# Third layer of a graph network: the order of four row products, one stripe buffer more, and an earlier release

## The chip, the cores and the metric

The kernel runs on one core of a Trainium2 chip. The metric is the device time of one execution in microseconds (us). The core has TensorE (PE, matrix products into the PSUM memory), VectorE (DVE), ScalarE (ACT), GpSimd (POOL) and SyncE (SP), which here only issues DMAs; 16 DMA engines move data between the main memory and the on-chip memory SBUF.

## The reference

The input is x (8 graphs, 2048 nodes, 64 features) and for each graph a dense adjacency matrix of 2048 x 2048 float32, 16 MB. Four graph layers follow one another, each with a residual and a layer norm. Cut to what matters:

```python
x = layernorm(x + L0(x, adj))     # K = 0.5*(adj + adj.T) * sigmoid(U @ U.T), normed by degree; K @ x
x = layernorm(x + L1(x, adj))     # three times relu(adj @ (h @ W + b)), then (h @ Wout + bout) * mask
x = layernorm(x + L2(x, adj))     # below
x = layernorm(x + L3(x, adj))     # (adj @ x + x) @ weight + bias, row norm, batch norm over all graphs, relu

def L2(input, adj, weight, bias):
    support = einsum('bnf,fo->bno', input, weight)
    out = einsum('bmn,bmo->bno', adj, support)      # adj transposed times the features
    return out + bias
```

The third layer, L2, is the one whose order is changed. It needs adj by its rows: with a stripe of 128 rows m, the product of x's 128 rows (64 features) with the stripe's 2048 columns is added to a sum over the 16 stripes. The other layers use a transposed copy of the matrix, split in two half-precision parts and kept on the chip for the whole graph (`at`); layer 2 doesn't find its float32 rows there and reads all 16 MB of the graph again.

## The kernel before

A graph passes these stages on TensorE: layer 0, in 16 stripes that are loaded, transposed and stored as `at` (with the last layer of the graph before woven in); the message layers of layer 1 over `at`; the row products of layer 2; then the next graph. Graph 0 is written out by itself, graphs 1 to 7 are a loop (`Fori`) on every engine. Each engine runs its own list of instructions in order; semaphores connect them. The order of the list is written by hand.

The end of a graph, on TensorE (`layers_0_to_2`): the last aggregate of layer 1, `aggregate_part(b, 2, 3, lo, hi)`, is a sum over 16 tiles j with three matmuls each (48 in all). It is cut in pieces of 3, 3, 3, 3 and 4 tiles, and after each piece comes one row product: 0, 1, 2, 3, 4. After row product 1 comes projection 2 (`project(1, wouts, 2)`), after row product 4 projection 3. ScalarE must have rectified the aggregate's part before each. Projection 3 yields the second half of layer 1's result; VectorE adds, norms and writes x, and signals `e_x`. Row products 5 to 15 follow one another, product 8 waits for the second half of x. Then `project_halves(2, ...)` and 12 matmuls whose result nobody uses (`fill`). A row product is 8 matmuls of 128x64 weights and 512 columns in float32, and ends with a signal on `l2_used`.

The stripes' buffers (line 262 on). A stripe is 128 rows of 2048 float32, 1 MB in one DMA. Five homes are used in turn: 0 the ring of rows, 1 the ring of column blocks, 2 and 3 the two slots of `pair` (which hold layer 1's messages until the aggregates that read them are over), and 4 the two half-size buffers `xs32` and `y`, filled by two DMAs. `L2_HOME[i]` names the home of stripe i, `L2_BEFORE[i]` the product that must be over before SyncE may issue load i (the last one that read the same home). Where home 2, 3 or 4 is first taken, SyncE waits for the aggregates (`agg`) instead: load 3 for those of the second message layer, load 8 for the last aggregate.

SyncE (line 324 on, and the loop from line 359) issues loads 0 to 15 of a graph in that order, each behind its wait, then turns to the next graph: it waits until 14 of the 16 products are over (`b * T - 2`), and issues x into `y` (line 363), then four column blocks of 256 KB and two halves of a row stripe of 512 KB for stripe 0 of layer 0. The loads for stripe 1, whose row half goes to `ht`, wait for the last projection of the graph. All these DMAs are on SyncE's one queue.

`ht` (2048 columns, 128 partitions, float32) holds the transposed features: ScalarE writes rectified aggregates into it, projections 0 to 3 read it, and after the last row product ScalarE evacuates the sums into it.

POOL adds bias to x for layer 2 into `xs32` (line 1376). As `xs32` is part of home 4, it waits until the product that reads home 4 is over (product 2) and until x is written.

`l2_used` is set to 4 (`OPEN_L2`) before the first graph so that waits with a negative offset hold at once.

Of the kernel before, what the change touches and what calls it, by code (L numbers as in the profile page):

```python
# [32 lines left out]
B, N, C, H = 8, 2048, 64, 128  # L33
T = N // P
# [3 lines left out]
RING = 4  # L38
Q = N // W
# [4 lines left out]
LAYERS = 3  # L44
# [6 lines left out]
def build(nc, x_in, adj, mask_in, ut, wscale, w0, w1, w2, wout, l2w, l3w, b0, b1, b2, bout, l2b, l3b,  # L51
          gamma, beta, ident_in, fold_in, pick_in, out):
    ctx = ExitStack()
    with ctx:
# [6 lines left out]
        def sems(name, n):  # L61
            return [sem(f"{name}{i}") for i in range(n)]
# [10 lines left out]
        y = sb("y", [P, NC_])  # L73
        gate = sb("gate", [P, 2, W])
        rows = sb("rows", [P, 2, W])
        ht = sb("ht", [P, N])
# [16 lines left out]
        wouts = sb("wouts", [H, C])  # L93
# [22 lines left out]
        HC2 = N // 2  # L116
# [28 lines left out]
        deg_done = sem("deg_done")  # L145
        d_done = sem("d_done")
        v_done = sem("v_done")
        l2_in = sems("l2_in", RING + 1)
        l2_used = sem("l2_used")
        at_used = sem("at_used")  # L150
        prod = sem("prod")
# [1 line left out]
        proj = sem("proj")  # L153
# [7 lines left out]
        relu = sem("relu")  # L161
# [88 lines left out]
        def natural(e, h):  # L250
# [9 lines left out]
        row_flat = row_ring[:, :, :].rearrange("p q w -> p (q w)")  # L260
        col_flat = col_ring[:, :, :, :].rearrange("p q t c -> p (q t c)")
        L2_SLOTS = tuple((buf[:, 0:HC2], buf[:, HC2:N]) for buf in (row_flat, col_flat, k_slot[:, 0, :], k_slot[:, 1, :]))\
            + ((xs32, y[:, :]),)
        L2_HOME = (0, 1, 4, 2, 0, 1, 2, 0, 3, 1, 2, 0, 3, 1, 2, 3)
        L2_TURN = tuple(L2_HOME[:i].count(h) for i, h in enumerate(L2_HOME))
        L2_BEFORE = {4: 0, 5: 1, 6: 3, 7: 4, 9: 5, 10: 6, 11: 7, 12: 8, 13: 9, 14: 10, 15: 12}

        PRODS = KP

# [6 lines left out]
        def aggs(b, k, n):  # L276

            return b * AGGS + (KP + (k - 1) * Q if k else 0) + n
# [18 lines left out]

        OPEN = 1
        OPEN_K = 2
        OPEN_L2 = RING  # L300

        def start_at_one(eng, *opened):
            for s in opened:
# [6 lines left out]
        def _(sp):  # L310
# [12 lines left out]
            def l2_load(b, i):  # L323

                src = adj[bass.ds(b, 1), i * P:(i + 1) * P, :].rearrange("a p c -> p (a c)")
                home = L2_HOME[i]
                if home < RING:
                    whole = (row_flat, col_flat, k_slot[:, 0, :], k_slot[:, 1, :])[home]
                    sp.dma_start(whole, src).then_inc(l2_in[home], 16)
                else:  # L330
                    for g in range(2):
                        sp.dma_start(L2_SLOTS[home][g], src[:, g * HC2:(g + 1) * HC2]).then_inc(l2_in[home], 16)
# [25 lines left out]
            sp.dma_start(w0row, w0[C - 1, :].partition_broadcast(P)).then_inc(consts_in, 16)  # L358
            with sp.Fori(0, B) as b:

                sp.wait_ge(l2_used, b * T - 2 + OPEN_L2)
                sp.wait_ge(y_out, (b + 1) * 16)
                sp.dma_start(x0[:, :], x_in[bass.ds(b, 1), :, :].rearrange("a p n -> p (a n)")).then_inc(x_in_done, 16)
                for q in range(Q):
                    col_block(b, 0, q)
                    if q % 2 == 0:
                        row_half(b, 0, 0, q // 2)
                sp.wait_ge(proj, b * 2 * EPI + OPEN)
                sp.wait_ge(u_step, W0_STEP - 1)
                blocks(b, 1, 1, rows_wait=False)  # L370
                with sp.Fori(1, TP) as jj:
                    for s in range(2):
                        blocks(b, jj * 2 + s, s)

                for i in range(T):
                    if i < 2:
                        for q in range(Q):
                            sp.wait_ge((row_used, turned)[i][q], (b + 1) * T + OPEN)
                    elif i == 2:
                        sp.wait_ge(agg, aggs(b, 0, KP))  # L380
                        sp.wait_ge(y_out, (b + 2) * 16)
                    elif i == 3:
                        sp.wait_ge(agg, aggs(b, 1, Q))
                    elif i == 8:
                        sp.wait_ge(agg, aggs(b, 2, Q))
                    else:
                        sp.wait_ge(l2_used, b * T + L2_BEFORE[i] + 1 + OPEN_L2)
                    l2_load(b, i)
# [18 lines left out]
        def _(pe):  # L407
# [22 lines left out]
            def project(e, weights, c):  # L430

                for t in range(c * TQ, (c + 1) * TQ):
                    mm = nc.tensor.matmul(natural(e, t // HALF)[:, t % HALF, :], ht[:, t * P:(t + 1) * P],  # L433
                                          weights, start=True, stop=True)
                if c % 2:
                    mm.then_inc(proj, 1)
# [45 lines left out]
            def aggregate_part(b, k, c, lo, hi):  # L482

                for j in range(lo, hi):
                    mm = agg_step(b, k, c, j, start=(j == 0), stop=(j == T - 1))
                if hi == T:
                    mm.then_inc(agg, 1)
# [46 lines left out]
            def row_product(b, i):  # L534

                home = L2_HOME[i]
                if home < RING:
                    pe.wait_ge(l2_in[home], (b * L2_HOME.count(home) + L2_TURN[i] + 1) * 16)
                else:
                    pe.wait_ge(l2_in[home], (b + 1) * 32)  # L540
                for q in range(KP):
                    for g in range(2):
                        mm = nc.tensor.matmul(acc[g * C:(g + 1) * C, KP + q, :], x[:, i * C:(i + 1) * C],  # L543
                                              L2_SLOTS[home][g][:, q * W:(q + 1) * W], start=(i == 0), stop=(i == T - 1))
                    if i == T - 1 and q == 0:
                        mm.then_inc(prod, 1)
                mm.then_inc(l2_used, 1)
# [85 lines left out]
            def layers_0_to_2(b, with_y=False):  # L633
# [39 lines left out]
                    project(1, wouts[:, :], c)  # L673
                aggregate_part(b, 2, 2, HALF, T)

                for i, (lo, hi) in enumerate(((0, 3), (3, 6), (6, 9), (9, 12), (12, T))):
                    aggregate_part(b, 2, 3, lo, hi)
                    if i == 0:
                        pe.wait_ge(e_x, b * 2 * EPI + 2 + 1)
                    row_product(b, i)  # L680
                    if i in (1, 4):
                        c = 2 + i // 4
                        pe.wait_ge(relu, (b * LAYERS + 2) * Q + c + 1)
                        project(1, wouts[:, :], c)
                for i in range(5, T):
                    if i == HALF:
                        pe.wait_ge(e_x, b * 2 * EPI + 2 + 2)
# [645 lines left out]
        def _(pool):  # L1333
# [29 lines left out]
            def residual(b, e):  # L1363

                all_x = x[:, :].rearrange("p (t c) -> p t c", c=C)
                bias_e = over_tiles(cbias[:, e - 1, :], T, C)
                if e == 1:
                    pool.wait_ge(x_lo, b * 4 + 2 + OPEN)
                    nc.gpsimd.tensor_tensor(sq_tiles, bias_e, spread_mask(b), ALU.mult).then_inc(res_step, 1)
                    pool.wait_ge(res_step, b + 1)  # L1370
                    nc.gpsimd.tensor_tensor(x[:, :], x[:, :], sq, ALU.add).then_inc(res_done, 1)
                    pool.wait_ge(res_done, b * 2 + 1)
                else:
                    pool.wait_ge(e_x, b * 2 * EPI + 4)
                    pool.wait_ge(l2_used, b * T + 3 + OPEN_L2)
                    nc.gpsimd.tensor_tensor(xs32.rearrange("p (t c) -> p t c", c=C), all_x, bias_e, ALU.add)\  # L1376
                      .then_inc(res_done, 1)

# [102 lines left out]
```

## Time and profile before

| | us |
|---|---|
| median of 3 runs | 2464.05 (2462.31 to 2469.86) |
| the profiled execution | 2473.12 |
| its span in the profile | 2471.3 |

| engine | busy us | share of the span |
|---|---|---|
| PE | 2170.7 | 88% |
| DVE | 1299.2 | 53% |
| ACT | 946.7 | 38% |
| POOL | 607.9 | 25% |

The page gives for every engine the time in which it ran an instruction; matmuls overlap in the pipeline, so a busy PE isn't one at its peak. The granted TensorE clock was 0.966 of full speed on the mean. The DMA engines moved 431.58 MB, 175 GB/s over the span. In the 40 slices of the page the DMA rate goes through eight waves, one for each graph, from about 20 to about 320 GB/s: high in layer 0, low in layer 1, high again in layer 2. The time is periodic: a graph takes about 289 us (883.46 to 1172.93 between two turns of the loop in the chain of waits).

### The profile page before, as it was taken

What the parts mean: (1) busy time and instruction counts of PE and PEld (TensorE: products, weight loads), DVE (VectorE), ACT (ScalarE), POOL (GpSimd) and SP (SyncE); (2) the same over time, 40 slices, a digit from 0 to 9 for tenths busy, and PEclk for the clock granted to TensorE, in tenths of its full rate; (3) what the DMA queues carried; (4) which work ended last, traced back from release to release, by engine and by line L of the source; (5) the groups of instructions that cost most, each with busy time, mean ns of one, the idle gap of its engine ahead of it and who ended that gap; (6) DMA issues with size and microseconds to landing.
All of it is one profiled execution on the core that took longest, in us unless ns stands there. A gap on an engine that the chain in (4) does not pass through costs nothing.

```text
span 2471.3 us, 41602 instructions
## 1 busy us (share of the span) xinstructions
PE 2170.7 (88%) x12788; PEld 990.4 (40%) x12788; DVE 1299.2 (53%) x2629; ACT 946.7 (38%) x1959; POOL 607.9 (25%) x596
## 2 busy tenths in 40 slices
PE   4889899998999989998999989999899989999810
PEld 2345344443445334443444434453344534454300
DVE  6940188313972169511893139721695118921179
ACT  5830177102751057410771127510573117710111
POOL 2410044101440024200441014400242004410055
PEclk9999999999999999999999999999999999999955
DMA  8920688017951389216880179513891168801431
GB/s 225 322 87 18 250 276 275 26 52 286 303 177 43 138 279 305 79 43 245 268 287 27 51 290 300 177 43 148 280 308 64 43 249 277 274 26 51 179 144 68
DMA packets 336873, 431.58 MB, mean 175 GB/s; under 512 B 17138, under 2 KB 280308, under 8 KB 321268
## 3 DMA queue, kind: packets, MB, share of 16 engines
q1 hardware_dynamic: 334048, 420.31, 51.0%
q10 hardware_dynamic: 2708, 9.44, 1.2%
q8 instruction: 106, 1.74, 0.3%
q14 instruction: 11, 0.09, 0.0%
HBM read 417.11 MB, written 12.58 MB: 174 GB/s over the span
## 4 chain that ended last, share of the span: by engine, by line
PE 71%; DMA 11%; DVE 8%; issue 6%; ACT 2%; POOL 1%; SPq 0%; ACTq 0%; DVEq 0%; POOLq 0%
PE acc L523 13%; PE side L415 9%; PE acc L478 9%; PE acc L479 9%; PE acc L480 9%; PE acc L426 8%; DMA pair<-adj 7%; PE acc L543 5%; DMA col_ring<-adj 4%; PE side L418 3%; PE side L468 2%; DVE at L940 1%; PE side L448 1%; ACT gate L726 1%; PE side L433 1%
## 5 line engine op out<-in xcount | busy, mean ns | idle before, releaser
L1339 POOL TENSOR_TENSOR pair<-pair,gate 128x512 f32<-128x512 f32 x256 | 326.0, 1273 | 672.4 <-DVE pair L939 644.7
L415 PE MATMUL side<-ident,col_ring 128*128 128x128 f32 x2048 | 339.8, 289 | 101.5 <-DVE at L940 35.4
L523 PE MATMUL acc<-at,xs 128*64 128x512 f16 x3072 | 392.0, 395 | 26.4 <-DVE xs L1048 23.4
L478 PE MATMUL acc<-at,pair 128*128 128x512 f16 (+1 forms) x1024 | 388.5, 379 | 0.0
L480 PE MATMUL acc<-at,pair 128*128 128x512 f16 (+1 forms) x1024 | 388.1, 379 | 0.0
L479 PE MATMUL acc<-at,pair 128*128 128x512 f16 (+1 forms) x1024 | 388.1, 379 | 0.0
L723 ACT ACTIVATE at<-side 128x512 f32 (+1 forms) x512 | 305.9, 598 | 202.0 <-PE side L415 170.1
L415 PEld LDWEIGHTS side<-ident,col_ring 128*128 128x128 f32 x2048 | 218.6, 142 | 393.2 <-issue 204.1
L940 DVE TENSOR_TENSOR at<-side,at 128x512 f32 (+1 forms) x512 | 349.3, 682 | 0.0
L726 ACT ACTIVATE gate<-side 128x512 f32<-128x512 f32 x512 | 305.0, 596 | 0.1
L426 PE MATMUL acc<-pair,v 128*64 128x512 f32 x1024 | 273.1, 617 | 6.1 <-POOL v L1352 6.1
L523 PEld LDWEIGHTS acc<-at,xs 128*64 128x64 f16 x3072 | 159.7, 112 | 225.0 <-issue 88.5
L801 ACT ACTIVATE ht<-acc 128x512 f32<-128x512 f32 x64 | 38.2, 597 | 524.6 <-PE acc L480 524.6
L1088 DVE TENSOR_TENSOR rows<-side,bias 128x512 f32<-128x512 f32 x64 | 44.0, 688 | 368.2 <-PE side L468 368.2
L1376 POOL TENSOR_TENSOR xs<-x,cbias 128x1024 f32<-128x1024 f32 x8 | 18.8, 2350 | 766.9 <-DVE x L1036 766.9
L939 DVE TENSOR_TENSOR pair<-row_ring,side 128x512 f32<-128x512 f32 x256 | 175.3, 685 | 54.4 <-ACT at L723 40.0
L418 PE MATMUL side<-ur,ul 128*128 128x512 bf16 x512 | 197.5, 386 | 0.0
L991 DVE TENSOR_TENSOR rows<-side,mask 128x512 f32<-128x512 f32 x16 | 11.1, 691 | 340.1 <-PE side L433 340.1
L939 DVE TENSOR_TENSOR pair<-ht,side 128x512 f32<-128x512 f32 x256 | 175.2, 684 | 18.6 <-ACT at L723 14.4
L945 DVE SCALAR_TENSOR_TENSOR pair<-pair,gate 128x512 f32<-128x512 f32 x256 | 174.6, 682 | 0.0
L732 ACT ACTIVATE pair<-pair 128x512 f32<-128x512 f32 x256 | 162.1, 633 | 4.0 <-POOL pair L1339 4.0
L478 PEld LDWEIGHTS acc<-at,pair 128*128 128x128 f16 (+1 forms) x1024 | 101.0, 99 | 139.3 <-issue 28.8
(154 smaller groups left out, 2046.0 us busy)
## 6 DMA issues: line engine op xcount, KB each, us to landing
col_ring<-adj SPq DMA_DIRECT2D x512, 256.0 KB, 5.1
row_ring<-adj SPq DMA_DIRECT2D x128, 512.0 KB, 5.7
ht<-adj SPq DMA_DIRECT2D x128, 512.0 KB, 5.6
pair<-adj SPq DMA_DIRECT2D x56, 1024.0 KB, 6.8
row_ring<-adj SPq DMA_DIRECT2D x32, 1024.0 KB, 4.9
col_ring<-adj SPq DMA_DIRECT2D x32, 1024.0 KB, 7.0
y<-x_in SPq DMA_DIRECT2D x8, 512.0 KB, 4.3
xs<-adj SPq DMA_DIRECT2D x8, 512.0 KB, 3.8
```

The source lines that it names most:

```text
L415: mm = nc.tensor.transpose(turn[:, q % 2, t * P:(t + 1) * P], col_ring[:, q, t, :], ident[:, :])
L418: nc.tensor.matmul(uu[:, q % 2, :], ul[:, bass.ds(i * P, P)], ur[:, q * W:(q + 1) * W], start=True, stop=True).then_inc(uu_done[q], 1)
L426: mm = nc.tensor.matmul(acc[g * C:(g + 1) * C, q, :], v[:, s, :], k_slot[:, s, c:c + W], start=first, stop=last)
L478: nc.tensor.matmul(out_c, hi, at_q(0, j, c), start=start, stop=False)
L479: nc.tensor.matmul(out_c, hi, at_q(1, j, c), start=False, stop=False)
L480: return nc.tensor.matmul(out_c, lo, at_q(0, j, c), start=False, stop=stop)
L523: mm = nc.tensor.matmul(acc[g * C:(g + 1) * C, home, :], xs[:, i, part_ * C:(part_ + 1) * C], at[:, h, i, c:c + W], start=(first and n == ...
L723: nc.scalar.activation(at_q(0, i, q), turn[:, q % 2, :], ACT.Copy).then_inc(at_hi[q], 1)
L726: nc.scalar.activation(gate[:, q % 2, :], uu[:, q % 2, :], ACT.Sigmoid).then_inc(gated[q], 1)
L939: nc.vector.tensor_tensor(k, row_slot(s)[:, q * W:(q + 1) * W], turn[:, q % 2, :], ALU.add).then_inc(row_used[q], 1)
L940: nc.vector.tensor_tensor(at_q(1, i, q), turn[:, q % 2, :], at_q(0, i, q), ALU.subtract)\
L1339: nc.gpsimd.tensor_tensor(k, k, gate[:, 0, :], ALU.mult).then_inc(k_done[q], 1)
```

## The change

- On TensorE the last aggregate is cut in two pieces, of 4 and 12 tiles. Row products 0 to 3 stand between them, and projection 2 after them. Row product 4 follows the second piece, then projection 3.
- A sixth home, number 5, is the buffer of transposed features `ht`. Stripes 9 and 13 go there; load 9 waits until projection 3 has read `ht`. Home 4 is used twice (stripes 2 and 6), so TensorE waits for 32 more on its semaphore at each turn.
- The homes are dealt anew: the column ring is used by stripes 1 and 5 only, the row ring by 0, 4 and 10, slot 0 by 3, 7, 11 and 14, slot 1 by 8, 12 and 15. `L2_BEFORE` follows.
- SyncE waits for 11 products instead of 14 before it issues the next graph's x and first stripe. POOL waits for product 6 instead of 2 before it writes `xs32`. `l2_used` starts at 7.

```diff
--- before.py
+++ after.py
@@ -145,7 +145,7 @@
         deg_done = sem("deg_done")
         d_done = sem("d_done")
         v_done = sem("v_done")
-        l2_in = sems("l2_in", RING + 1)
+        l2_in = sems("l2_in", RING + 2)
         l2_used = sem("l2_used")
         at_used = sem("at_used")
         prod = sem("prod")
@@ -260,10 +260,10 @@
         row_flat = row_ring[:, :, :].rearrange("p q w -> p (q w)")
         col_flat = col_ring[:, :, :, :].rearrange("p q t c -> p (q t c)")
         L2_SLOTS = tuple((buf[:, 0:HC2], buf[:, HC2:N]) for buf in (row_flat, col_flat, k_slot[:, 0, :], k_slot[:, 1, :]))\
-            + ((xs32, y[:, :]),)
-        L2_HOME = (0, 1, 4, 2, 0, 1, 2, 0, 3, 1, 2, 0, 3, 1, 2, 3)
+            + ((xs32, y[:, :]), (ht[:, 0:HC2], ht[:, HC2:N]))
+        L2_HOME = (0, 1, 4, 2, 0, 1, 4, 2, 3, 5, 0, 2, 3, 5, 2, 3)
         L2_TURN = tuple(L2_HOME[:i].count(h) for i, h in enumerate(L2_HOME))
-        L2_BEFORE = {4: 0, 5: 1, 6: 3, 7: 4, 9: 5, 10: 6, 11: 7, 12: 8, 13: 9, 14: 10, 15: 12}
+        L2_BEFORE = {4: 0, 5: 1, 6: 2, 7: 3, 10: 4, 11: 7, 12: 8, 13: 9, 14: 11, 15: 12}
 
         PRODS = KP
 
@@ -297,7 +297,7 @@
 
         OPEN = 1
         OPEN_K = 2
-        OPEN_L2 = RING
+        OPEN_L2 = 7
 
         def start_at_one(eng, *opened):
             for s in opened:
@@ -324,8 +324,8 @@
 
                 src = adj[bass.ds(b, 1), i * P:(i + 1) * P, :].rearrange("a p c -> p (a c)")
                 home = L2_HOME[i]
-                if home < RING:
-                    whole = (row_flat, col_flat, k_slot[:, 0, :], k_slot[:, 1, :])[home]
+                if home != RING:
+                    whole = (row_flat, col_flat, k_slot[:, 0, :], k_slot[:, 1, :], None, ht[:, :])[home]
                     sp.dma_start(whole, src).then_inc(l2_in[home], 16)
                 else:
                     for g in range(2):
@@ -358,7 +358,7 @@
             sp.dma_start(w0row, w0[C - 1, :].partition_broadcast(P)).then_inc(consts_in, 16)
             with sp.Fori(0, B) as b:
 
-                sp.wait_ge(l2_used, b * T - 2 + OPEN_L2)
+                sp.wait_ge(l2_used, b * T - 5 + OPEN_L2)
                 sp.wait_ge(y_out, (b + 1) * 16)
                 sp.dma_start(x0[:, :], x_in[bass.ds(b, 1), :, :].rearrange("a p n -> p (a n)")).then_inc(x_in_done, 16)
                 for q in range(Q):
@@ -383,6 +383,8 @@
                         sp.wait_ge(agg, aggs(b, 1, Q))
                     elif i == 8:
                         sp.wait_ge(agg, aggs(b, 2, Q))
+                    elif i == 9:
+                        sp.wait_ge(proj, b * 2 * EPI + 4 + OPEN)
                     else:
                         sp.wait_ge(l2_used, b * T + L2_BEFORE[i] + 1 + OPEN_L2)
                     l2_load(b, i)
@@ -534,10 +536,8 @@
             def row_product(b, i):
 
                 home = L2_HOME[i]
-                if home < RING:
-                    pe.wait_ge(l2_in[home], (b * L2_HOME.count(home) + L2_TURN[i] + 1) * 16)
-                else:
-                    pe.wait_ge(l2_in[home], (b + 1) * 32)
+                loads = 1 if home != RING else 2
+                pe.wait_ge(l2_in[home], (b * L2_HOME.count(home) + L2_TURN[i] + 1) * 16 * loads)
                 for q in range(KP):
                     for g in range(2):
                         mm = nc.tensor.matmul(acc[g * C:(g + 1) * C, KP + q, :], x[:, i * C:(i + 1) * C],
@@ -673,15 +673,16 @@
                     project(1, wouts[:, :], c)
                 aggregate_part(b, 2, 2, HALF, T)
 
-                for i, (lo, hi) in enumerate(((0, 3), (3, 6), (6, 9), (9, 12), (12, T))):
-                    aggregate_part(b, 2, 3, lo, hi)
-                    if i == 0:
-                        pe.wait_ge(e_x, b * 2 * EPI + 2 + 1)
+                aggregate_part(b, 2, 3, 0, 4)
+                pe.wait_ge(e_x, b * 2 * EPI + 2 + 1)
+                for i in range(4):
                     row_product(b, i)
-                    if i in (1, 4):
-                        c = 2 + i // 4
-                        pe.wait_ge(relu, (b * LAYERS + 2) * Q + c + 1)
-                        project(1, wouts[:, :], c)
+                pe.wait_ge(relu, (b * LAYERS + 2) * Q + 3)
+                project(1, wouts[:, :], 2)
+                aggregate_part(b, 2, 3, 4, T)
+                row_product(b, 4)
+                pe.wait_ge(relu, (b * LAYERS + 2) * Q + 4)
+                project(1, wouts[:, :], 3)
                 for i in range(5, T):
                     if i == HALF:
                         pe.wait_ge(e_x, b * 2 * EPI + 2 + 2)
@@ -1372,7 +1373,7 @@
                     pool.wait_ge(res_done, b * 2 + 1)
                 else:
                     pool.wait_ge(e_x, b * 2 * EPI + 4)
-                    pool.wait_ge(l2_used, b * T + 3 + OPEN_L2)
+                    pool.wait_ge(l2_used, b * T + 7 + OPEN_L2)
                     nc.gpsimd.tensor_tensor(xs32.rearrange("p (t c) -> p t c", c=C), all_x, bias_e, ALU.add)\
                       .then_inc(res_done, 1)
 
```

## Rows read from the trace of the kernel before

**Rows 1.** The page's chain that ended last: shares of the span by engine.
```profile
PE 71%; DMA 11%; DVE 8%; issue 6%; ACT 2%; POOL 1%; SPq 0%; ACTq 0%; DVEq 0%; POOLq 0%
```

**Rows 2.** TensorE's timeline, graph 2: start, us, line, out<-in, count, idle before. L543: row products.
```profile
829.27 0.38 PE L478 MATMUL acc<-at,pair 128*128 128x512 f16 x1
...
831.00 0.38 PE L480 MATMUL acc<-at,pair 128*128 128x512 f16 x1
831.31 1.94 PE L543 MATMUL acc<-row_ring,x 128*64 128x512 f32 x8
...
848.55 1.94 PE L543 MATMUL acc<-row_ring,x 128*64 128x512 f32 x8
850.42 1.10 PE L433 MATMUL side<-wouts,ht 128*128 128x64 f32 x8
...
855.43 1.94 PE L543 MATMUL acc<-row_ring,x 128*64 128x512 f32 x8 [0.33 <-DMA row_ring<-adj]
858.04 1.94 PE L543 MATMUL acc<-pair,x 128*64 128x512 f32 x8 [0.67 <-DMA pair<-adj]
860.52 1.94 PE L543 MATMUL acc<-col_ring,x 128*64 128x512 f32 x8 [0.54 <-DMA col_ring<-adj]
864.44 1.94 PE L543 MATMUL acc<-pair,x 128*64 128x512 f32 x8 [1.98 <-DMA pair<-adj]
...
874.36 1.94 PE L543 MATMUL acc<-pair,x 128*64 128x512 f32 x8 [0.52 <-DMA pair<-adj]
876.90 1.94 PE L543 MATMUL acc<-pair,x 128*64 128x512 f32 x8 [0.60 <-DMA pair<-adj]
```

**Rows 3.** SyncE's timeline, graph 2: loads 4, 6, 7, 11 and the next x.
```profile
833.29 0.33 SPq L329 DMA_DIRECT2D row_ring<-adj  x1
...
846.10 0.33 SPq L329 DMA_DIRECT2D pair<-adj  x1
850.66 0.33 SPq L329 DMA_DIRECT2D row_ring<-adj  x1
...
857.54 0.33 SPq L329 DMA_DIRECT2D row_ring<-adj  x1
...
874.12 0.33 SPq L363 DMA_DIRECT2D y<-x_in  x1
```

**Rows 4.** The chain of waits, graph 2: start, us, what. Load 15.
```profile
871.52 5.33 DMA pair<-adj
```

**Rows 5.** DMA queues from 856 to 872, graph 2: packets, MB, share of engines.
```profile
q8 instruction: 1, 0.02, 0.4%
```

**Rows 6.** DMA queues from 281 to 298, graph 0: the only queue.
```profile
q1 hardware_dynamic: 977, 7.13, 100.9%
```

**Rows 7.** The chain of waits, graph 0: products 8 and 15.
```profile
281.68 1.95 PE acc L543 x8
...
299.83 1.94 PE acc L543 x8
```

**Rows 8.** Timelines of ScalarE and VectorE, graph 2: after the last aggregate and projection 3.
```profile
848.65 0.60 ACT L801 ACTIVATE ht<-acc 128x512 f32<-128x512 f32 x1 [18.59 <-PE acc L480]
...
851.67 0.69 DVE L991 TENSOR_TENSOR rows<-side,mask 128x512 f32<-128x512 f32 x1 [22.42 <-PE side L433]
...
855.82 0.69 DVE L1036 SCALAR_TENSOR_TENSOR x<-rows,rstd 128x512 f32<-128x512 f32 x1
```

**Rows 9.** The chain of waits where the loop turns, graphs 2 and 5.
```profile
883.46 3.66 issue
...
1746.87 3.04 issue
```

**Rows 10.** Stretches around the turn, graphs 1 and 2; third column from the end: granted clock.
```profile
589.00:613.00 24.00, 19.21 (x131) 9.71 (x129) 14.80 (x31) 13.19 (x26) 4.24 (x4) 0.86 0.65 203
878.00:902.00 24.00, 19.03 (x136) 9.73 (x132) 15.85 (x34) 14.13 (x28) 4.95 (x5) 0.93 0.70 216
```

## The prediction

> **What bounds the kernel now.** I read the page's chain first: it is on TensorE for 71% and on a DMA for 11%, and no other engine has more than 8% [rows 1]. Most of the DMA share must be one place, so I then read TensorE's own instructions in time order over the end of one graph, graph 2 (counted from 0); the others repeat it [rows 2]. Up to the fourth projection TensorE never stops. From product 7 on each row product starts only when its stripe lands: its work takes 1.87 us (product 4, 848.55 to 850.42), but the starts are about 2.5 us apart (858.04 to 860.52, 874.36 to 876.90). Third I read SyncE's issues over the same stretch [rows 3] and the chain there [rows 4]. They show why: load 4 goes at 833.3, load 6 only at 846.1, load 7 at 850.7. A load waits for the product that frees its buffer, and the first five products stand between pieces of the aggregate of 1.9 us and more. Three stripes in 17.4 us are 7.5 us of transfer at the pace above, so the DMA engines have idle time here, and then nine stripes (loads 7 to 15) must come through in one stream after 850.66.
>
> The end of that stream sets the graph's end. Load 7 is issued at 850.66 and its product starts at 855.43: 4.77 from issue to use when nothing is ahead. Eight more landings at 2.5 give 855.43 + 20.0 = 875.4. The measured start of product 15 is 876.90. The missing 1.4 is one interval that is not 2.5: product 9 starts at 860.52 and product 10 at 864.44, 3.92 apart. In that stretch the instruction queue moves one 16 KB packet [rows 5]. Graph 0 has none there [rows 6], and from its product 8 to its product 15 it takes 18.15 [rows 7] against 18.86 here. I take the packet as the cause of the 1.4.
>
> **The change, part by part.** All in graph 2's times, to be done eight times.
>
> (a) *Four products in a row.* Product 0 moves behind three aggregate matmuls more: 831.31 + 3 x 0.216 = 831.96 (eight matmuls from 829.27 to 831.00 take 1.73). Products 1 to 3 follow at 833.8, 835.7, 837.6 and end at 839.4. Their stripes have long been there (no product before 7 waits for a DMA). The number of matmuls up to the last aggregate is the same. Three alternations fall away; a product starts 0.31 after the last aggregate matmul where the step is 0.216, so each saves 0.1, or 0.2 if the way back costs as much. Bounds 0 and 0.6; I take 0.3, the part that a row shows. Product 4 then starts at 848.25, projection 3 at 850.1, product 5 at 851.1. The wait for x's first half moves behind work, so it costs nothing: it passed at 831.31 already.
>
> (b) *Loads 4 to 7 go out early.* SyncE issues about 2.1 after a product's start (product 7 at 855.43 is over at 857.3, load 11 goes at 857.54). So loads 4, 5, 6, 7 are issued at 834.1, 835.9, 837.8, 839.7, and at 4.77 for the first and 2.5 each they are in by 846.4. Load 6 is two DMAs of half size instead of one; if it took twice its 2.5 the four would be in at 848.9, still before product 6. Cost 0. This is what the change brings: two stripes more (6 and 7) are in before the stream starts.
>
> (c) *Load 8* waits, as before, for the end of the last aggregate (slot 1 of the messages). ScalarE saw that at 848.65 [rows 8]; now 848.35, issue 848.5, usable 853.3. Before, SyncE stood at load 7 until 850.66, and load 8 came after it.
>
> (d) *Load 9 goes to the transposed features* and waits for projection 3. This wait is new, and loads 10 to 15 and the next graph's first loads are queued behind it on SyncE. VectorE saw projection 3 at 851.67, 1.25 after it began; so now at 851.35, issue 851.45, usable 856.2; load 10, one SyncE issue later (0.5), is behind it in the stream: 858.7.
>
> (e) *The rest of the stream.* Product 5 at 851.1, 6 at 853.0, 7 at 854.85, 8 at 856.7 with its stripe there. The second half of x is written by 856.5 before [rows 8], so by 856.2 now: half a microsecond of cover, and lateness up to 1 us would still be hidden by what follows. Load 11 waits for product 7: issued 857.0, usable 861.7. Loads 12 and 13 are issued at 858.8 and 860.7, usable one after the other at 864.2 and 866.7; load 14 (after product 11) 869.2, load 15 (after product 12) 871.7. Short form: product 15 = 851.45 + 4.77 + 6 x 2.5 + 0.5 (hole before load 11) = 871.7. The stream has seven stripes instead of nine. With the instruction packet falling into it again (it comes at a place in TensorE's program, and that place, about product 9, is still inside the stream) 1.4 more: 873.1, against 876.9. That is 3.8 per graph; without the packet 5.2. The bounds of (e): 5.2 above, and below 2.4, if a second such delay fell into it.
>
> The Trainium skill (DMA: Bandwidth & Descriptors, Bandwidth) gives the HBM limit of one core as about 358 GB/s and says that it binds for loads from HBM. By it a stripe would take 2.93 us, an estimate from that page, product 15 would start at 851.45 + 4.77 + 6 x 2.93 + 0.5 = 874.3 without the packet, and the gain would be 2.6 instead of 5.2. The trace disagrees: 1.05 MB each 2.5 us is 420 GB/s; the measured interval is used, and the rule's chance is inside rival 4.
>
> (f) *The column buffer is given up sooner.* The next graph's x, four column blocks and two row halves were issued from 874.12, after product 13. Now they need only product 10 and come right after load 15's issue, at 867. They queue behind load 15. Nothing on TensorE waited for them at the turn as far as the rows say, so this is worth 0; 1 us at most.
>
> (g) *POOL's residual* waits for product 6 instead of 2. Product 6 ends at 854.9, x is ready at 856.2, as before the later one. The sum it makes is needed after product 15. Cost 0. The semaphore's first value (7 for 4) moves no time.
>
> **What follows the products.** After product 15: evacuation, projection, 12 filling matmuls, then 3.66 us in which the chain waits for nothing that the profile shows [rows 9]. If that gap starts from TensorE's arrival, the gain is passed on whole; in graph 5 it is 3.04, at the same place. The Trainium skill (Runtime: NRT & Kernel Launch, Instruction fetch mechanics) says that a taken branch out of the fetched pages forces a fetch before execution goes on. The gap stands where TensorE's loop over graphs turns, which fits; no row here names its end. By that rule the gap moves with TensorE.
>
> **Sum.** Graph 0 has no packet in its stream: before, product 15 starts 0.7 earlier relative to product 8, so it gains 4.5. 4.5 + 7 x 3.8 = 31.1. The profiled execution took 2473.12 (span 2471.3, 1.8 around it): 2442.0. It stands 9 above the median of 2464.05, 0.4%; the difference is taken as it is: 2464.05 - 31.1 = 2433.
>
> TensorE's granted clock adds a spread of its own: the 24 us around a graph's turn are at 0.93 in graph 2 and at 0.86 in graph 1 [rows 10]: 0.07 x 24 = 1.7 us, half speed (1.2 GHz) for a stretch after the same gap. Which graphs get the longer stretch will be dealt anew; over eight turns I allow 4 us either way.
>
> **Rivals.**
> 1. *The packet costs nothing now* (it falls in the hole before load 11, or before load 9 lands). For: the hole is 0.5 and the start of the stream is near. Against: TensorE reaches the place at 858.6, when load 11 is due to begin. Then every graph gains 5.2, graph 0 4.5: 41, so 2423. Chance 0.14.
> 2. *The gain is swallowed at the turn*: the 3.66 gap ends at something that doesn't move with TensorE, or stage 0's column loads make up the difference. For: the row names no cause. Against: the x and column loads move 7 us forward, more than TensorE, and VectorE's and ScalarE's chains start from product 15. Time 2464, no change. Chance 0.07.
> 3. *The other side: the early loads of the next graph share the DMA engines with loads 14 and 15 instead of queuing behind them.* They are 2.5 MB, 6.2 us of stream. If load 15 waits for all of it, a graph ends 6.2 - 3.8 = 2.4 later: 8 x 2.4 = 19, so 2483. It decides once more than 3.8 us of those loads go ahead. Against: x was issued at 874.12 with load 15 in flight, and product 15 still started 2.54 after product 14, the pace of the stream [rows 2, 3]. Loads 14 and 15 are nearer to x now, but x is still issued after them on the same queue. Chance 0.04.
> 4. *Loads 4 to 7 early don't shorten the stream* (the change does not do what it says): only a part, down to half of the 31, is seen because intervals grow or the new wait for projection 3 is seen late by SyncE. 2449. Chance 0.05, at the range's edge.
>
> **Numbers.** Forecast 2433, chance 0.70. What a measurement can tell from no change here is 0.3%, 7.4 us. Range: below, rival 1 with the clock's luck, 2419; above, half of the gain, 2449. Faster: forecast, rivals 1 and 4, 0.89; same 0.07 (rival 2); slower 0.04 (rival 3).
>
> **What would show it.** Loads 4 to 7 issued within 6 us, about 834 to 840 in graph 2's time; load 8 about 2.7 earlier than before; product 8 without a wait; products 9 to 15 about 2.2 apart on average instead of 2.7; nine products that wait for their stripe (7 to 15) become four or five, the first of them 11 or 12; from product 0's start to product 15's end 43 us against 47.45; the gap at the turn still 3 to 4 us. The prediction is wrong if products 9 to 15 are still 2.5 apart from product 8 at 856.7, if load 15 lands more than 6 us after its issue plus what is ahead of it, or if the graphs' period falls by less than the product stretch does.

## The result, and the profile after

The changed kernel takes 2447.34 us (median of 7 runs, 2440.91 to 2453.14); the kernel before took 2473.1 in the runs beside it (7 runs, 2462.31 to 2475.49). The ratio is 0.9902, 95% interval 0.9885 to 0.992: 24 us faster, against 31 forecast. The forecast's 2433 started from 2464.05, the median of the first three runs of the kernel before; over seven runs that median is 2473.1. So of the 14 us between 2433 and 2447.34, 9 come from the starting value and 5 from the sum. The profiled execution took 2446.84, with a span of 2445.0 (2473.12 and 2471.3 before).

The page's chain, shares by engine, answers to [rows 1]: the DMA share falls from 11% to 8%.

```profile
PE 73%; DVE 9%; DMA 8%; issue 5%; ACT 2%; POOL 1%; SPq 0%; ACTq 0%; DVEq 0%; POOLq 0%
```

TensorE's timeline in graph 3, which is typical (start, us, line, operation, count, idle before), answers to [rows 2]; L543 are the row products.

```profile
1104.60 1.94 PE L543 MATMUL acc<-row_ring,x 128*64 128x512 f32 x8
...
1120.43 1.94 PE L543 MATMUL acc<-row_ring,x 128*64 128x512 f32 x8
1122.29 1.10 PE L435 MATMUL side<-wouts,ht 128*128 128x64 f32 x8
1123.33 1.94 PE L543 MATMUL acc<-col_ring,x 128*64 128x512 f32 x8
...
1132.13 1.94 PE L543 MATMUL acc<-row_ring,x 128*64 128x512 f32 x8
1134.62 1.94 PE L543 MATMUL acc<-pair,x 128*64 128x512 f32 x8 [0.55 <-DMA pair<-adj]
1137.11 1.94 PE L543 MATMUL acc<-pair,x 128*64 128x512 f32 x8 [0.55 <-DMA pair<-adj]
1139.57 1.94 PE L543 MATMUL acc<-ht,x 128*64 128x512 f32 x8 [0.52 <-DMA ht<-adj]
1143.83 1.94 PE L543 MATMUL acc<-pair,x 128*64 128x512 f32 x8 [2.33 <-DMA pair<-adj]
1146.36 1.94 PE L543 MATMUL acc<-pair,x 128*64 128x512 f32 x8 [0.59 <-DMA pair<-adj]
1148.23 2.00 PE L450 MATMUL side<-l2ws,ht 64*128 64x64 f32 x32
```

Products 5 to 9 (from 1123.33 on) run without a wait. Product 10 starts 1.89 after product 9 instead of 1.72, so it waits 0.17 for its stripe (0.2 to 0.4 in graphs 1 to 7); the view names only longer waits. From product 11 on the stream sets the pace again, at 2.5. One interval doesn't fit: product 13 starts at 1139.57 and product 14 at 1143.83, 4.26 apart. SyncE's issues in the same graph answer to [rows 3].

```profile
1106.58 0.33 SPq L329 DMA_DIRECT2D row_ring<-adj  x1
...
1123.57 0.33 SPq L329 DMA_DIRECT2D ht<-adj  x1
1124.14 0.33 SPq L329 DMA_DIRECT2D row_ring<-adj  x1
1128.88 1.91 SPq L329 DMA_DIRECT2D pair<-adj  x2
1132.31 0.33 SPq L329 DMA_DIRECT2D ht<-adj  x1
1136.73 2.82 SPq L329 DMA_DIRECT2D pair<-adj  x2
1140.27 0.33 SPq L363 DMA_DIRECT2D y<-x_in  x1
```

Load 9 goes to `ht` right after projection 3, 0.24 after product 5 starts; load 14 is issued at 1136.73, after product 11, and is used at 1143.83, 7.1 later. The next x goes at 1140.27, 8.0 before the last projection (874.12 and 878.76 before, 4.6).

Here is where the two profiled executions differ, taken from such rows in all graphs ("C" is the start of a graph's last projection, L448 before and L450 after; "the next first unit", below, is the first transpose of the next graph's layer 0, L415 and L417):

| stretch, mean of one graph, us | before | after | gain, all graphs |
|---|---|---|---|
| first projection of layer 1's result to product 5 | 29.09 | 28.32 | 6.2 |
| product 5 to product 15 | 25.32 | 23.07 | 18.0 |
| product 15 to C | 1.87 | 1.97 | -0.8 |
| C to the first product of the last layer, graphs 1 to 6 | 9.62 | 8.84 | 4.7 |
| everything else (layers 0, 1, start and end) | | | -1.8 |
| span | 2471.3 | 2445.0 | 26.3 |

The mean granted TensorE clock was 0.966 of full speed before and 0.964 after. 0.002 of 2445 us is 4.9 us, an estimate of what the clock alone can have taken; the -1.8 of the fifth row is within it.

### The profile page after: what moved, and what is told of

It reads as the page before. It is cut to its first block, busy times and chain, and to the rows that moved or that the text cites. A ratio compares the mean times of both kernels' runs of the same rounds, so it can differ in the third digit from the quotient of the medians.

```text
span 2445.0 us, 41563 instructions
## 1 busy us (share of the span) xinstructions
PE 2148.4 (88%) x12690; PEld 998.7 (41%) x12788; DVE 1298.6 (53%) x2629; ACT 947.7 (39%) x1959; POOL 609.0 (25%) x596
## 4 chain that ended last, share of the span: by engine, by line
PE 73%; DVE 9%; DMA 8%; issue 5%; ACT 2%; POOL 1%; SPq 0%; ACTq 0%; DVEq 0%; POOLq 0%
PE acc L525 14%; PE side L417 9%; PE acc L480 9%; PE acc L482 9%; PE acc L481 9%; PE acc L428 8%; PE acc L543 7%; DMA pair<-adj 4%; DMA col_ring<-adj 3%; PE side L420 2%; PE side L470 2%; DVE at L941 1%; PE side L450 1%; PE side L435 1%; ACT gate L727 1%
## 5 line engine op out<-in xcount | busy, mean ns | idle before, releaser
L417 PE MATMUL side<-ident,col_ring 128*128 128x128 f32 x2048 | 338.9, 289 | 89.5 <-DVE at L941 39.5
L417 PEld LDWEIGHTS side<-ident,col_ring 128*128 128x128 f32 x2048 | 218.1, 142 | 378.5 <-issue 196.0
L420 PE MATMUL side<-ur,ul 128*128 128x512 bf16 x414 | 159.6, 385 | 0.0
```

The source lines that it names most:

```text
L417: mm = nc.tensor.transpose(turn[:, q % 2, t * P:(t + 1) * P], col_ring[:, q, t, :], ident[:, :])
L420: nc.tensor.matmul(uu[:, q % 2, :], ul[:, bass.ds(i * P, P)], ur[:, q * W:(q + 1) * W], start=True, stop=True).then_inc(uu_done[q], 1)
```

## Experiments

All ratios are to the kernel before. The experiments ran in three groups (1 to 4; 5, 6, 8 and 9; 7 and 10), each on a chip of its own with runs of the kernel before beside it (medians 2472.57, 2471.62 and 2470.97); kernels of different groups are compared by their ratios. "Product 5 to 15" is the mean over the eight graphs of one profiled execution, unless a graph is named.

**1. The order alone** (`order4`: the kernel before with the new order of TensorE).

```diff
-                for i, (lo, hi) in enumerate(((0, 3), (3, 6), (6, 9), (9, 12), (12, T))):
-                    aggregate_part(b, 2, 3, lo, hi)
+                aggregate_part(b, 2, 3, 0, 4)
...
+                for i in range(4):
+                    row_product(b, i)
```

> The kernel before with the new order alone: row products 0 to 3 in a row, five homes dealt as before. Theory (the gain is the two stripes that are in before the stream starts): load 6 goes out early, after product 3, but load 7 still waits for product 4, so the stream of stripes 7 to 15 starts where it did. From product 0's start to the projection after product 15 about 46.0 instead of 47.4 us, of which 0.65 is product 0's later start; in all 2 to 7 us faster than before, ratio 0.997 to 0.999. Rival (the order itself carries the gain): at least half of it, 12 us or more, ratio 0.995 or lower.

Measured 2461.09 (2458.05 to 2468.45), ratio 0.9953 (0.9935 to 0.997): more than the 2 to 7 us of the theory, and just short of the rival's 12. The profile gives the order 0.41 a graph from the first projection to C, 3.3 in all, and nothing in product 5 to 15 (25.7 against 25.3). The turn after C gives 2.9 more; another 3.2 lie in layer 0 of graph 0, whose sums are folded at 136.04 instead of 139.24, in a part that no edit touches; the twelve profiles scatter there from 136.0 to 141.4. The granted clock is higher too: 0.969 in the median run against 0.966 of the kernel before, which on 2460 us is an estimated 7 us. So the stretch behaves as the theory said, and the 11.5 us in total hold a part that goes with the clock. Why more clock was granted isn't shown, and by the total alone the rival (0.995) lies inside the interval; what speaks against it is the stretch, and experiment 2.

**2. The homes alone** (`home6`: the changed kernel with TensorE's old order).

```diff
-                aggregate_part(b, 2, 3, 0, 4)
...
+                for i, (lo, hi) in enumerate(((0, 3), (3, 6), (6, 9), (9, 12), (12, T))):
```

> The changed kernel with the old order: the last aggregate in five pieces, a row product after each, but six homes dealt as in the change and the early release of the column buffer. Theory: loads 6 and 7 go out after products 2 and 3, 6 and 2 us before the stream, so both are nearly in and the stream has seven stripes: 17 to 24 us faster than before, ratio 0.990 to 0.993, within 6 us of the changed kernel. Rival (the order carries the gain): 12 us or less faster than before.

Measured 2450.64 (2447.09 to 2461.59), ratio 0.9921 (0.99 to 0.9942), 19.5 us faster than before; even the upper end of the interval is 14 us. Product 5 to 15 takes 23.11 without the new order, as much as with it (23.07). From the first projection to C the homes alone gain 16.9 us in all graphs, the order alone 3.3, the change 23.4. The sixth home and the new dealing carry the gain; the rival is refuted.

**3. The early release undone** (`late_next`).

```diff
-                sp.wait_ge(l2_used, b * T - 5 + OPEN_L2)
+                sp.wait_ge(l2_used, b * T - 2 + OPEN_L2)
-        OPEN_L2 = 7
+        OPEN_L2 = 4
```

> The changed kernel, but SyncE waits for 14 products instead of 11 before it issues the next graph's x and first stripe. Theory A (the instruction fetch where TensorE's loop turns queues behind these loads on the DMA engines): the product stretch stays at 43.8 us, the time from the last projection to the next graph's first unit goes from 6.6 back to about 8.2, stage 0 gives most of it back; in all 1 to 6 us slower than the changed kernel. Theory B (the turn shortened for another reason): turn stays at 6.6, no difference.

Measured 2444.85 (2436.18 to 2448.51), ratio 0.9886 (0.9868 to 0.9905): not slower than the change. The time from C to the next first unit is 6.97, between the 6.3 of the change and the 8.2 of before. Theory A's sign for the turn is right, its sizes for the turn and the total are not. Product 5 to 15 takes 23.22, though the next x now goes out only after product 13. The early release is worth nothing that can be measured, and it isn't what delays the last stripes either.

**4. An even dealing** (`even`).

```diff
-        L2_HOME = (0, 1, 4, 2, 0, 1, 4, 2, 3, 5, 0, 2, 3, 5, 2, 3)
+        L2_HOME = (0, 1, 4, 2, 0, 1, 4, 2, 3, 5, 0, 1, 4, 2, 3, 5)
-        L2_BEFORE = {4: 0, 5: 1, 6: 2, 7: 3, 10: 4, 11: 7, 12: 8, 13: 9, 14: 11, 15: 12}
+        L2_BEFORE = {4: 0, 5: 1, 6: 2, 7: 3, 10: 4, 11: 5, 12: 6, 13: 7, 14: 8, 15: 9}
```

SyncE then waits for product 12 before the next x, and POOL for product 12 before it writes `xs32`; `l2_used` starts at 5.

> The changed kernel with the six homes dealt in an even round: 0 1 4 2 0 1 4 2 3 5 0 1 4 2 3 5, so that from load 10 on each load waits for a product six back, and the next graph's x for product 12. Theory A (holes: loads 11, 14 and 15 are issued too late for the stream to be full): product 5 to product 15 takes 21.2 to 21.8 us instead of 23.1, 8 to 15 us faster than the changed kernel. Theory B (one DMA engine of the sixteen is late, whatever the issue times): 22.5 to 23.1 us, no more than 4 us faster.

Measured 2426.88 (2424.83 to 2429.13), ratio 0.982 (0.9803 to 0.9836), some 20 us below the change and more than the 8 to 15 of theory A. Product 5 to 15 takes 21.37, as theory A said; that and what lies around it in the stretch up to C is 14.5 of the 20. The rest lies outside that stretch, in layers whose instructions are the same. The granted clock is 0.968 against 0.964, in the median run as in the profile, an estimated 10 us on 2425, so it can account for that rest; whether the dealing brings the clock isn't shown. TensorE's timeline in graph 3, products 13 to 15:

```profile
1133.15 1.94 PE L543 MATMUL acc<-pair,x 128*64 128x512 f32 x8 [0.54 <-DMA pair<-adj]
1135.64 1.94 PE L543 MATMUL acc<-pair,x 128*64 128x512 f32 x8 [0.55 <-DMA pair<-adj]
1138.12 1.94 PE L543 MATMUL acc<-ht,x 128*64 128x512 f32 x8 [0.54 <-DMA ht<-adj]
```

The interval of 4.26 is 2.49. Theory A holds, and B, a late engine whatever the issue times, falls.

**5 and 6. The instruction packet moved** (`before_pad`, `after_pad`): 64 small matmuls in TensorE's wait at the start.

```diff
-            pe.wait_ge(u_step, W0_STEP - 1)
             pe.wait_ge(const_made, 1)
+            for _ in range(64):
+                nc.tensor.matmul(acc[:, 3, 0:C], ident16[:, :], ident16[:, 0:C], start=True, stop=True)
+            pe.wait_ge(u_step, W0_STEP - 1)
```

> The kernel before with 64 small matmuls more at TensorE's start, in the 24 us in which it waits for VectorE anyway. They shift every later place of TensorE's program by 128 instructions, half of one 16 KB instruction packet, so the packet no longer falls between products 9 and 10 in graphs 1 to 7. Theory A (the packet costs the stream 1.4 us): the interval from product 9 to 10 becomes 2.5 instead of 3.8, product 5 to 15 about 24.3 instead of 25.3, 4 to 10 us faster than before. Theory B (the packet only happens to stand there): the long interval stays.

Measured 2461.88 (2452.46 to 2466.01), ratio 0.996 (0.9943 to 0.9977). Products 9 and 10 of graph 2, which were 3.92 apart:

```profile
853.98 1.94 PE L543 MATMUL acc<-col_ring,x 128*64 128x512 f32 x8 [0.55 <-DMA col_ring<-adj]
856.47 1.94 PE L543 MATMUL acc<-pair,x 128*64 128x512 f32 x8 [0.56 <-DMA pair<-adj]
```

In graphs 1 to 7 product 5 to 15 goes from 25.40 to 23.94. In graph 0, where the packet now falls, product 9 to 10 goes from 2.48 to 3.88. That the packet cost the stream of before 1.4 a graph is shown.

> The changed kernel with the same 64 small matmuls at the start. The forecast gave the packet 1.4 us a graph here too. Theory A: product 5 to product 15 takes 21.7 instead of 23.1 in graphs 1 to 7, 8 to 12 us faster than the changed kernel. Theory B (loads 14 and 15 are asked for when the stream has all but run dry, and the packet has little to do with it; graph 0, which has no packet in its stream, takes as long): the long interval from product 13 to 14, about 4.2, stays, and the gain is 0 to 5 us.

Measured 2445.57 (2440.23 to 2450.12), ratio 0.9896 (0.9872 to 0.992): no different from the change. Product 5 to 15 stays at 23.03 in graphs 1 to 7 (23.06 with the packet). Its long intervals are now two or three of 2.8 to 4.1 (5.1 once), mostly 11 to 12, 13 to 14 and 14 to 15, rather than one of 4.2. Graph 0, where the packet now falls, takes 21.37, less than without it (23.18). Theory B holds for the gain, though not in that the long interval stays in its place: after the change the packet is not what the graph waits for.

**7. One load earlier** (`one_early`): stripe 14 in the column ring, so load 14 follows load 13 at once, and the next x waits for product 14. The waits and the first value of `l2_used` follow.

```diff
-        L2_HOME = (0, 1, 4, 2, 0, 1, 4, 2, 3, 5, 0, 2, 3, 5, 2, 3)
+        L2_HOME = (0, 1, 4, 2, 0, 1, 4, 2, 3, 5, 0, 2, 3, 5, 1, 3)
```

> The changed kernel with one stripe in another home: stripe 14 goes to the column ring (free after product 5) instead of slot 0 (free after product 11), so load 14 is issued right behind load 13, after product 9, and not after product 11. The next graph's x and first stripe must then wait for product 14. Theory A (the 4.2 us from product 13 to 14 come from load 14's late issue): that interval is 2.5 in all graphs; product 5 to 15 takes 21.3 to 22.3 instead of 23.1, unless load 15, which still waits for product 12, shows a hole of its own. Theory B (one DMA engine is late in any case): the interval stays over 3.5. In all: the product stretch gains 5 to 12 us, the later first loads of the next graph cost 5 to 20, as they are now 5 us later against the product's end; ratio to the kernel before 0.985 to 0.996.

Measured 2448.93 (2447.73 to 2453.84), ratio 0.991 (0.988 to 0.994). Graph 2, TensorE's products 13, 14 and 15, and below it the only load that is issued late, load 15:

```profile
855.06 1.94 PE L543 MATMUL acc<-ht,x 128*64 128x512 f32 x8 [0.56 <-DMA ht<-adj]
857.53 1.94 PE L543 MATMUL acc<-col_ring,x 128*64 128x512 f32 x8 [0.53 <-DMA col_ring<-adj]
861.45 1.94 PE L543 MATMUL acc<-pair,x 128*64 128x512 f32 x8 [1.98 <-DMA pair<-adj]
```

```profile
854.68 0.33 SPq L329 DMA_DIRECT2D pair<-adj  x1
```

Product 13 to 14 is 2.47, and the long interval has moved to product 14 to 15: 3.92, with 6.8 from issue to use. The delay goes with the load that is issued when the stream is about to run dry, not with stripe 14. In all eight graphs the first of the two is 2.5 and the second 3.0 to 4.4. The sum, 23.02, is the same; the gain that theory A allowed went into load 15's hole, as its reservation said.

The DMA engines show what load 15 does in its last stretch (start:end, length, busy time of PE, PEld, DVE, ACT and POOL, granted clock, DMA share, GB/s):

```profile
852.50:855.00 2.50, 1.94 (x8) 0.48 (x8) 0.00 (x0) 0.00 (x0) 0.00 (x0) 1.00 1.02 429
859.00:861.40 2.40, 0.47 (x4) 0.00 (x0) 0.00 (x0) 0.00 (x0) 0.00 (x0) 1.00 0.45 140
```

In the full stream the sixteen engines are all busy and move 429 GB/s. In the last 2.4 us before product 15 they are busy for 0.45 of the time and move 140 GB/s: most engines are through, and the stripe waits for the last few. The trace's records of single packets show how that comes about. In the full stream a stripe is 128 packets of 8 KB, eight for each engine, and a packet takes 0.31 us; in graph 3 of `even` none between products 11 and 15 takes more than 0.33. In graph 3 of the change, 28 packets between products 12 and 14 take more than 0.4 us, the longest 1.26. In graph 2 of `one_early` 13 do between products 14 and 15, the longest 1.05. An engine that meets such packets ends late, and the stripe with it. What stretches them isn't shown.

The late release of the next x has its price here, as the expectation said. The instruction packet at the turn comes 6.4 after C in graph 2. From C to the next first unit it takes 8.74 in graphs 1 to 6 (6.32 in the change), and to the first product of the last layer 10.45 (8.84). So the early release of experiment 3 is worth nothing as against product 13, but one product later costs 1.6 a turn.

**8. Two stripes exchanged** (`even2`): against `even`, stripe 9 is in the row ring and stripe 10 in `ht`, where stripe 15 stays. The waits follow: load 9 waits for product 4, load 10 for projection 3, load 15 for product 10.

```diff
-        L2_HOME = (0, 1, 4, 2, 0, 1, 4, 2, 3, 5, 0, 1, 4, 2, 3, 5)
+        L2_HOME = (0, 1, 4, 2, 0, 1, 4, 2, 3, 0, 5, 1, 4, 2, 3, 5)
```

> The even dealing of homes, with stripe 9 in the row ring (free after product 4) and stripe 10 in the transposed features (free after projection 3): 0 1 4 2 0 1 4 2 3 0 5 1 4 2 3 5. Load 9 can go 1 us earlier, at 850.3 instead of 851.45 in the forecast's clock. Theory (the stream is full from load 9 on, so its end follows its start): product 15 is 0.4 to 1 us earlier in each graph, 3 to 8 us faster than the even dealing, about 2422. Rival (the end is set by something in the stream): no difference.

Measured 2422.48 (2416.77 to 2426.68), ratio 0.9805 (0.9778 to 0.9831). Product 5 to 15 takes 20.97, 0.4 less than the even dealing: the expected size. By the total alone it can't be told from `even`, as the intervals overlap. Both are faster than both kernels of this case.

**9. Half of the next graph's first loads later** (`half_next`): `even2` with the wait for the last projection moved from behind the first loads to between them.

```diff
                 for q in range(Q):
+                    if q == 2:
+                        sp.wait_ge(proj, b * 2 * EPI + OPEN)
                     col_block(b, 0, q)
```

> Like even2, but of the next graph's first loads only x, two column blocks and one row half (1.5 MB) go out early; the other two column blocks and the second row half wait for the graph's last projection. Theory A (the instruction fetch where TensorE's loop turns waits for the data that is queued on the DMA engines): from the last projection to the next graph's first unit it takes about 5.5 us instead of 6.9; whether the total gains depends on stage 0, which gets these loads later: between 5 us faster and 8 us slower than even2. Theory B: the turn stays at 6.9.

Measured 2425.54 (2421.54 to 2425.87), ratio 0.9814 (0.9789 to 0.9839), not to be told from `even2`. From C to the next first unit it takes 5.55 instead of 6.98: theory A. The DMA queues in the 3 us after C of graph 2 (packets, MB, share), first this kernel, then `even2`:

```profile
q1 hardware_dynamic: 526, 0.31, 34.0%
q8 instruction: 1, 0.02, 2.2%
```

```profile
q1 hardware_dynamic: 1193, 1.02, 111.9%
```

With little data queued the instruction packet comes within 3 us (2.4 after C); with the engines full it doesn't (4.0 in `even2`). The first unit starts 3.0 after the packet does in both, and 2.8 to 3.0 after it in graphs 1 to 6 of the kernels before and after the change. But the total gains nothing, and TensorE's timeline behind that point shows why:

```profile
859.88 2.00 PE L451 MATMUL side<-l2ws,ht 64*128 64x64 f32 x32
861.82 2.76 PE L570 MATMUL acc<-at,ident 128*128 128x512 f16 x12
865.28 0.63 PE L418 MATMUL side<-ident,col_ring 128*128 128x128 f32 x4 [0.70 <-issue]
...
868.73 1.49 PE L526 MATMUL acc<-at,xs 128*64 128x512 f16 x12 [2.60 <-DVE xs L1050]
```

After its first unit TensorE waits 2.60 for VectorE's low part of x. From C to the first product of the last layer it is 8.83 to 8.85 in graphs 1 to 6 of this kernel, of the change and of `even2` alike. The norm's chain on VectorE and ScalarE is the floor there; before, the packet came later than the chain (8.84 to 9.99).

**10. `even2` with the packet moved** (`even2_pad`, the edit of 5).

> even2 with the 64 small matmuls at the start that move the instruction packet out of the stream. Theory A (in this dealing the stream has slack at its start, where the packet falls; graph 0 without a packet takes 20.85 and the others 20.84 to 21.25): no gain in the product stretch, within 4 us of even2. Rival (the packet costs 1.4 us a graph here too): 8 to 11 us faster than even2.

Measured 2426.03 (2419.15 to 2435.14), ratio 0.9801 (0.9774 to 0.9828); product 5 to 15 takes 21.13 against 20.97. Theory A: where the stream has slack the packet costs nothing.

## Why the prediction was right, and where its size was off

- *What bounds the kernel, and the short form* (stripes still to come after projection 3): right. Loads 4 to 7 went from 1106.58 to 1111.87 in graph 3, within 6 us as forecast; product 8 had its stripe; the first product with a wait to speak of is 11, as said. Experiments 1 and 2 put the gain on the homes.
- *The number*: partly luck. From the first projection to C the change gained 23.4 us, three quarters of the 31.1 that were forecast for just that part. 4.7 more came at the turn, where the forecast had nothing; without them the time would have been about 2452, above its range.
- *The signs that the forecast named*: from product 0's start to product 15's end it is 43.7 (43 forecast, 47.4 before), and the period of a graph fell from 288.2 to 284.8. But one sign of being wrong did appear. Products 9 to 15 are 2.69 apart in the mean of all graphs, as before (2.71) and not 2.2, and from product 8 on it is 2.55. (The 2.2 doesn't fit the forecast's own times either: from 858.6 to 873.1 it is 2.4.) Of the 2.25 gained between products 5 and 15, 1.36 lie between 5 and 8, which no longer wait, and 0.89 behind them, where the forecast had 2.5.
- *(a) The order*: sized at 0.3 a graph, measured 0.8 (29.09 to 28.32), above the upper bound of 0.6. The bound took the way back from a product to the aggregate to cost no more than the way there, 0.1. In graph 2 of the kernel before the aggregate goes on at 833.18, 1.87 after product 0 (831.31), while products in a row start 1.72 to 1.77 apart. So an alternation costs 0.10 there and 0.15 back, and three of them 0.75.
- *(d) The wait for projection 3*: as worked out. VectorE saw projection 3 1.26 after its start (1122.29 and 1123.55), and load 9 was issued 0.02 later. The second half of x is written 0.14 before product 8 starts (0.24 in graph 0), where the forecast had half a microsecond; it still holds nothing up.
- *(e) The rest of the stream*: here the size failed. The forecast had product 15 start 22.0 after product 5, it was 23.07. The step that fails is the rule by which load 14 was timed: 4.77 from issue, or 2.5 behind the load before it. In graph 3 it took 7.1 from issue, with stripe 13 used 2.84 after that issue. Experiments 4 and 7 show that the excess of about 1.8 belongs to a load issued when the stream has nearly run out. Only graph 2 escaped most of it (21.87).
- *The packet's 1.4*: right for the stream of before (experiment 5), wrong as a term after the change (experiment 6, and graph 0, which has no packet in its stream and took 23.18 all the same). The forecast gave graph 0 4.5 for that reason; from its first projection to C it gained 2.4. Rival 1 had named why: the packet is swallowed by the hole before load 11. In graph 3 product 10 comes late and 11 and 12 follow at 2.49; in graph 0 product 10 is on time and 11 to 12 takes 2.93; in both product 12 starts 13.8 after product 5. Rival 1's time (2423) didn't come, because load 14's delay took its place. Against the forecast without a packet (20.6) graph 3's stretch took 2.4 more: 0.7 up to product 12 and 1.8 at load 14 (in the mean of all graphs 2.5, of which 0.9 and 1.5). That the 1.4 put in for the packet covered a little over half of it is luck.
- *(f) The column buffer*: 0, 1 us at most; measured nothing (experiment 3).
- *What follows the products*: passed on whole, and 0.8 a turn more, because the packet at the loop's turn no longer comes after VectorE's chain. The forecast took the gap as fixed to TensorE's arrival and missed that its end also hangs on the data queue (experiments 7 and 9). The Trainium skill (Runtime: NRT & Kernel Launch, Instruction fetch mechanics) says that a taken branch out of the fetched pages forces a fetch before execution goes on. The trace agrees as far as it goes: a packet of 16 KB moves there, at 1150.82 in graph 3, 2.59 after C, and the first unit starts 2.93 after it.
- *The stripe's time*: 2.49 for 1.05 MB is 421 GB/s. The 358 GB/s of the Trainium skill (DMA: Bandwidth & Descriptors, Bandwidth), weighed in the prediction, don't bind here; the same section gives them as each core's share when both cores of a pair stream, and one core ran here.
- *Rivals 2 and 3* (swallowed at the turn; early loads share the engines with the last two stripes) didn't happen. In `even` the next x is issued while the stream still runs and products 13 to 15 keep 2.49, and in `late_next` and `one_early` the late stripe is late though x goes out later. *Rival 4*: loads 4 to 7 did shorten the stream, but its "intervals grow" is what load 14 did, and the measured 2447.34 is nearer to its 2449 than to 2433.

The sum by the measured terms: 6.2 + 18.0 - 0.8 + 4.7 - 1.8 = 26.3 us in the profiled executions against 31.1.

Open: why a load issued near the end of a stream lands about 1.8 us later than both its 4.77 and the stripe ahead of it would have it. Experiment 7 shows the form that it takes, single packets of 0.4 to 1.3 us where 0.31 is usual, but not what stretches them.

## What to carry to other kernels

A stream of transfers that bounds a stage is priced by how many are still to come when its last free buffer opens; another buffer is worth one transfer's time for each one that it lets in before that. Deal buffers in an even round, so that each load depends on a reader as far back as there are buffers: the dealing alone, with the same six homes, made 20 us here, of which 14.5 are shown in the stretch of the products. The sixth home with the change's dealing made 19.5 (experiment 2); it wasn't run with the old dealing. Before counting on a gain at a turn, look for the second chain that ends there.

## What the runs showed that was not expected

- An instruction packet of 16 KB delayed a full stream of stripes by 1.4 us (`before_pad`, ratio 0.996), and nothing where the stream had a hole behind it (`after_pad`, `even2_pad`). Its place in the program can be shifted by 64 idle matmuls at the start.
- A load of 1 MB issued to idle DMA engines was usable after 4.8 to 5.0 us (load 7 before). Issued as the stream ran out, it mostly took about 7 (load 14 after 5.5 to 7.7, load 15 in `one_early` 5.9 to 7.2), and in `one_early` the DMA engines were more than half idle in the last 2.4 us of it (0.45).
- The instruction packet at a loop's turn comes later when data is queued on the DMA engines: C to the first unit 5.55 us with 1.5 MB issued early, 6.98 with 2.5 MB.
